# The opening of a fused loop rearranged: coefficient weighting, one join, one product and the degree matmuls change engine or place

### Which function is being tuned?

```python
h = x @ W
agg = jnp.einsum('ben,bnf->bef', alpha, h)
beta = jax.nn.sigmoid((h @ a_gn)[:, None, :] + (agg @ a_ge)[:, :, None])
all_he = beta[..., None] * h[:, None, :, :] + (1.0 - beta[..., None]) * agg[:, :, None, :]
deg = jnp.maximum(adj.sum(-1), 1.0)[:, None]
industry = jnp.einsum('nm,bmf->bnf', adj / deg, x @ W_ind)
all_he = jax.nn.elu(all_he)
...
coefs1 = jax.nn.softmax(logits2, axis=-1)
g = jnp.einsum('bne,benf->bnf', coefs1, all_he)
...
coefs2 = jax.nn.softmax(attn_scores(pair), axis=-1)
out = jnp.einsum('bnk,bnkf->bnf', coefs2, pair)
```

### Which lines change?

The weighting of the coefficients moves from GpSimd to VectorE, right behind the reciprocal. Pair 2 is joined by VectorE instead of GpSimd. GpSimd's product `kept` moves from behind pair 5 to behind pair 1. The copy of the high part moves between the relu and the exponential of pair 2, and the subtraction for the low part from behind the y of pair 4 to behind the y of pair 3. The degree matmuls, in pieces of 5, 6 and 5 in the passes 2, 3 and 4 before, become 8 in pass 3 and 8 in pass 4, so the first of them stand behind the beta spread of pair 4. TensorE gets 6 dummy matmuls in pass 1 and 3 in pass 2 (`keep_busy`: 128 x 128 by 512 columns of ones, into a bank of PSUM that is overwritten later). One wait (`v_lo`) moves ahead of the loop.

```diff
--- before.py
+++ after.py
@@ -199,7 +199,7 @@
         norm = LayerNorm(nc, k, sb, sem, None)
         block = ctx.enter_context(nc.Block())
 
-        by_vector = [PAIRS - 1]
+        by_vector = [2, PAIRS - 1]
         by_pool = [s for s in range(PAIRS) if s not in by_vector]
         FIRST_TURN = RING - 1
 
@@ -261,14 +261,11 @@
             for t in range(NT):
                 pool.dma_start(k.mask[:, t, :], a["adj"][tile(t), :]).then_inc(S["adj_in"], 16)
 
-            pool.wait_ge(S["rweight_done"], 1)
-            pool.tensor_tensor(coef_rows[:, :, :], coef_rows[:, :, :], rweight[:, :].unsqueeze(2).broadcast_to([128, NT, EDGES]),
-                               ALU.mult).then_inc(S["coef_done"], 1)
             for s in by_pool:
                 ys = y[s % RING][:, :]
                 pool.wait_ge(S["e_done"], s + 1)
                 pool.tensor_tensor(ys, ys, e[s % 4][:, :], ALU.add).then_inc(S["t_pool"], 1)
-                if s == 5:
+                if s == 1:
                     pool.wait_ge(S["coef_lo"], 1)
                     pool.tensor_tensor(kept[:, :], coef[:, :].bitcast(F32), beta_whole[:, :], ALU.mult).then_inc(S["kept_done"], 1)
                 if s == 10:
@@ -388,25 +385,26 @@
                 last = pe.matmul(beta_ps[0][:, ch], sel[:, 0, :, :].rearrange("p a c -> p (a c)"), beta[:, ch], start=True, stop=True)
             last.then_inc(S["beta_f"], 1)
             pe.wait_ge(S["lg_done"], 1)
+            pe.wait_ge(S["v_lo"], 1)
             for s in range(PAIRS + 5):
                 if s + 1 < PAIRS:
                     wait(pe, S["y_done"], s)
                     spread(beta_ps[(s + 1) % 2], s + 1, beta, S["beta_f"])
+                if s == 1:
+                    keep_busy(pe, g_ps[:, 0:512], ones, 6)
+                if s == 2:
+                    keep_busy(pe, g_ps[:, 0:512], ones, 3)
                 if s == 2:
                     pe.wait_ge(S["coef_done"], 1)
                     pe.wait_ge(S["th_done"], 2)
                     for t in range(NT):
                         last = pe.transpose(coef_ps[0:EDGES, tile(t)], coef_rows[:, t, :], k.ident[:, :])
                     last.then_inc(S["coefT_f"], 1)
-                    pe.wait_ge(S["ones_set"], 2)
-                    pe.wait_ge(S["v_lo"], 1)
+                if s == 3:
                     pe.wait_ge(S["adjT_in"], 16 * NT)
-                    degrees(0, range(5))
-                if s == 3:
-                    degrees(0, range(5, NT))
-                    degrees(1, range(3))
+                    degrees(0, range(NT))
                 if s == 4:
-                    degrees(1, range(3, NT)).then_inc(S["deg_f"], 1)
+                    degrees(1, range(NT)).then_inc(S["deg_f"], 1)
                 if s == 5:
                     pe.wait_ge(S["deg_row_done"], 1)
                     for t in range(NT):
@@ -540,6 +538,9 @@
                 ys, es = y[s % RING][:, :], e[s % 4][:, :]
                 act.wait_ge(S["y_done"], s + 1)
                 act.activation(ys, ys, ACT.Relu, bias=agg[:, 1, s:s + 1], scale=-1.0).then_inc(S["w_done"], 1)
+                if s == 2:
+                    act.wait_ge(S["coefT_f"], 1)
+                    act.activation(coef[0:64, :], coef_ps[0:EDGES, :], ACT.Copy).then_inc(S["coef_hi"], 1)
                 act.wait_ge(S["w_done"], s + 1)
                 if s >= 4:
                     joined(act, s - 4)
@@ -547,9 +548,6 @@
                 if s == 0:
                     act.wait_ge(S["lg_less"], 1)
                     act.activation(coef_rows[:, :, :], coef_rows[:, :, :], ACT.Exp).then_inc(S["coef_exp"], 1)
-                if s == 2:
-                    act.wait_ge(S["coefT_f"], 1)
-                    act.activation(coef[0:64, :], coef_ps[0:EDGES, :], ACT.Copy).then_inc(S["coef_hi"], 1)
                 if s == 4:
                     act.wait_ge(S["deg_f"], 1)
                     act.activation(deg_row, g_ps[0:1, :], ACT.Copy).then_inc(S["deg_row_done"], 1)
@@ -690,7 +688,10 @@
                     dve.reduce_sum(weight[:, :], coef_rows[:, :, :], axis=AX_X).then_inc(S["weight_done"], 1)
                     dve.wait_ge(S["weight_done"], 1)
                     dve.reciprocal(rweight[:, :], weight[:, :]).then_inc(S["rweight_done"], 1)
-                if s == 4:
+                    dve.wait_ge(S["rweight_done"], 1)
+                    dve.tensor_tensor(coef_rows[:, :, :], coef_rows[:, :, :], rweight[:, :].unsqueeze(2).broadcast_to([128, NT, EDGES]),
+                                      ALU.mult).then_inc(S["coef_done"], 1)
+                if s == 3:
                     dve.wait_ge(S["coef_hi"], 1)
                     dve.tensor_tensor(coef[64:128, :], coef_ps[0:EDGES, :], coef[0:64, :].bitcast(F32), ALU.subtract).then_inc(S["coef_lo"], 1)
                 if s == 5:
```

### What does the profiler show before the change?

How to read it: one execution, slowest core, us unless ns; L and a number is a source line. 1 busy time by engine, 2 the same in 40 slices (tenths; PEclk the granted TensorE clock), 3 DMA queues, 4 the chain that set the end, 5 groups by cost and what they waited for, 6 DMA issues and landing times. The chain is left out here.

```text
span 456.4 us, 6465 instructions; the slowest of 8 cores (454.6 to 456.4 us)
## 1 busy us (share of the span) xinstructions
PE 413.4 (91%) x2240; PEld 317.4 (70%) x2242; DVE 362.2 (79%) x580; ACT 325.8 (71%) x508; POOL 215.2 (47%) x182
## 2 busy tenths in 40 slices
PE   6968889989989999999999999999999994989993
PEld 4635578667866787878788787878875773844782
DVE  6768969999758989999898989989955976864512
ACT  4586898999647888878788878878854872485231
POOL 3658998999016053445443453545513403184201
PEclk9979999999979999999999999999999997899998
DMA  5996400000000211101101212102100000000001
GB/s 104 259 213 134 88 2 1 0 1 0 2 0 0 25 23 25 22 12 15 25 23 25 24 25 23 15 11 24 24 1 1 1 0 1 1 1 1 0 1 23
DMA packets 13955, 13.43 MB, mean 29 GB/s; under 512 B 8482, under 2 KB 9698, under 8 KB 13922
## 3 DMA queue, kind: packets, MB, share of 16 engines
q1 hardware_dynamic: 11618, 6.72, 9.6%
q0 software_dynamic: 2304, 6.29, 6.3%
HBM read 14.82 MB, written 0.29 MB: 33 GB/s over the span
## 5 line engine op out<-in xcount | busy, mean ns | idle before, releaser
L1087 DVE TENSOR_TENSOR heads_PTl<-heads_T_ps,heads_PTh 128x512 fp32r<-128x512 f32 x128 | 83.7, 687 | 10.1 <-ACT heads_PTh L982 10.1
L1082 DVE CUSTOM_DVE_ANT_0 heads_neg<-layer_S_ps,program_mask 128x1024 f32<-128x1024 f32 x64 | 77.9, 1220 | 9.9 <-PE layer_S_ps L884 9.1
L982 ACT ACTIVATE heads_PTh<-heads_T_ps 128x512 fp32r<-128x512 f32 x128 | 69.1, 589 | 22.0 <-PE heads_T_ps L896 21.8
L991 ACT ACTIVATE heads_P<-heads_neg,heads_nmax 128x1024 f32<-128x1024 f32 x64 | 74.1, 1157 | 12.9 <-DVE heads_nmax L1082 10.5
L270 POOL TENSOR_TENSOR first_y<-first_y,first_e 128x1024 f32<-128x1024 f32 x31 | 73.4, 2398 | 4.4 <-ACT first_e L546 3.9
L884 PE MATMUL layer_S_ps<-heads_x_cols,heads_y_st 128*128 128x512 f32 x256 | 70.7, 399 | 3.2 <-DVE heads_y_st L1045 2.6
L896 PE MATMUL heads_T_ps<-program_ident,heads_P 128*128 128x128 f32 x512 | 68.4, 274 | 1.9 <-DVE heads_PTl L1087 1.9
L896 PEld LDWEIGHTS heads_T_ps<-program_ident,heads_P 128*128 128x128 f32 x512 | 59.4, 141 | 12.8 <-DVE heads_PTl L1087 4.9
L884 PEld LDWEIGHTS layer_S_ps<-heads_x_cols,heads_y_st 128*128 128x128 f32 x256 | 47.1, 188 | 18.5 <-DVE heads_y_st L1045 5.6
L907 PE MATMUL heads_O_ps<-heads_PTh,heads_x_rows 128*128 128x512 f32 x128 | 56.6, 442 | 0.0
L907 PE MATMUL heads_O_ps<-heads_PTl,heads_x_rows 128*128 128x512 f32 x128 | 50.6, 395 | 0.0
(11 more groups left out here) (392 smaller groups left out, 780.4 us busy)
## 6 DMA issues: line engine op xcount, KB each, us to landing
program_adjT<-in_adjT_dram POOLq DMA_DIRECT2D x8, 512.0 KB, 10.2
heads_rB<-row_dram SPq DMA_DIRECT2D x14, 256.0 KB, 4.5
program_mask<-in_adj_dram POOLq DMA_DIRECT2D x8, 256.0 KB, 19.9
program_wT<-in_WhT_dram SPq DMA_DIRECT2D x2, 256.0 KB
program_w_twice<-in_L_gnn_Wh_dram SPq DMA_DIRECT2D x2, 256.0 KB
program_x<-in_x_dram SPq DMA_DIRECT2D x1, 256.0 KB, 3.5
first_y<-in_HT_dram SPq DMA_DIRECT2D x1, 256.0 KB, 5.3
first_y<-in_xT_dram SPq DMA_DIRECT2D x1, 256.0 KB, 6.3
```

What stands on the lines that cost most here:

```text
L982: act.activation(PTh[n % 4][:, :], t_bank(t_item(n // 8, n % 8))[:, :], ACT.Copy).then_inc(pt_hi, 1)
L991: act.activation(P[c % 2][:, i % 4, :], neg[i % 2][:, :], ACT.Exp, bias=nmax[:, i % 2, :], scale=-1.0, accum_out=den[c % 2][:, i % 4:i % 4 ...
L1082: dve.tensor_tensor_reduce(neg[i % 2][:, :], S_ps[r % 2][:, :], k.mask[:, i, :], -1.0, 3.0e38, ALU.add, ALU.min, nmax[:, i % 2, :]).then_i ...
L1087: dve.tensor_tensor(PTl[n % 4][:, :], t_bank(t_item(n // 8, n % 8))[:, :], PTh[n % 4][:, :].bitcast(F32), ALU.subtract).then_inc(pt_lo, 1)
```

### How fast was the old version?

| what | value |
|---|---|
| time, median of 3 runs (lowest, highest) | 459.13 us (458.38, 459.2) |
| profiled execution, its own time | 458.1 us |
| its span, the slowest of 8 cores | 456.4 us (454.6 to 456.4 us over the cores) |
| busy: PE, DVE, ACT, POOL | 91%, 79%, 71%, 47% |
| y (L680 DVE), mean of one | 1276 ns |
| product (L715 DVE), mean of one | 1214 ns |
| join (L270 POOL), mean of one | 2398 ns |
| weighting of the coefficients (L265 POOL), start and duration | 27.54 us, 1.04 us |
| subtraction of the row maxima (L686 DVE), same shape as the weighting | 0.69 us |
| copy of the coefficients' high part (L552 ACT), start and duration | 30.78 us, 1.00 us |
| subtraction for the low part (L695 DVE), start and duration | 34.87 us, 1.22 us |

### What happened to the run time?

Change in run time: +0.38%.

The changed kernel takes 460.19 us (median of 14 runs) against 458.12 us for the kernel before in the same runs: a ratio of 1.0038, 95% interval 1.0026 to 1.0049. It is slower.

What follows compares the result with a forecast made beforehand. The loop's opening was taken as bound by a chain through all engines; ScalarE's 3 x 1.15 + 3 x 1.06 + 1.00 us from 29.45 to 37.2 brought the seventh y 1.3 us earlier, hence 457.9 us, range 456.9 to 459.0.

Steps and rivals of the forecast that it cites:

- VectorE pays 0.69 us plus one join of about 1.2 us, both inside what was idle time: Opening of the first layer's loop: coefficient division (0.69 us) and one join (about 1.2 us) fit in VectorE's idle time.
- The chain that the forecast summed: Loop opening: ScalarE runs without a gap from 29.45 to 37.2 us, so the seventh y comes 1.3 us earlier.
- VectorE's own work fits below that chain: Loop opening: VectorE's low part, y, join, first product and y end at 37.9 us, without delaying ScalarE's chain.
- That TensorE's clock was worth something: Loop opening: clock at half from about 26 us slows TensorE's transposes and degree matmuls; nine dummy matmuls fill its gap.
- The clock falls in spite of the dummy matmuls: Loop opening, strongest way to slower: degree matmuls at 0.43 us each, degree row at 39.5, time 460.0 us; slower had chance 0.07.
- So the gain is kept, with some tenths lost to new meetings: Behind the opening: order holds up to the wait for the turns at 59.50 us, keeping the 1.3 us less some tenths.

### Why was the prediction wrong?

The prediction was 457.9 us, faster by 1.2 than the 459.13 then on record; measured was a ratio of 1.0038 (1.0026 to 1.0049), 460.19 against 458.12 us. Two causes together make it, one in the loop and one in the seam behind it.

**"VectorE pays 0.69 us plus one join of about 1.2 us, both inside what was idle time": this step failed first.** They took 1.51 and 2.34 us, 1.96 us more together than forecast, and they were on the path: the seventh y of the loop came 19.1 to 19.3 us behind the first where 18.0 was forecast, no earlier than before (18.9 to 19.3).

The chain that the forecast summed was not the one that failed. ScalarE copied the degree row 14.98 us behind the first y, 14.8 by the forecast and 16.1 before (the forecast's terms add up to 37.1 and not to its 37.2, which changes nothing). What did not hold is that VectorE's own work fits below that chain: its first product ended at 37.60 us, TensorE's coefficient spread waited for it until 37.65, and the degree row's transposes behind that spread started at 38.78, a microsecond after the row was there.

The reason is GpSimd. Both VectorE operations read two tensors from SBUF and were issued while GpSimd ran one of its own, and they ended 0.56 and 1.09 us after GpSimd's end, which is 0.13 us less each than they take alone. With GpSimd made to stand aside for them they took 0.69 and 1.22 us, the seventh y came 17.33 us behind the first, the loop (from the first y to the last gate matmuls) was 1.84 us shorter than that of the changed kernel, and the kernel took 458.46 us. The Trainium skill, "SBUF — State Buffer", section "Who interferes with whom", states that a VectorE instruction with two inputs in SBUF contends with a GpSimd instruction that reads SBUF, and that the one that came second is blocked until the first is done. The traces agree: GpSimd's `kept` ended at 35.38 us, VectorE's join issued at 34.13 ended at 36.47, 1.09 after it. The forecast took VectorE's cost from rows in which its second operand lies in PSUM or GpSimd stands still. The trace of the kernel before already had such a meeting, at the end of the loop, where VectorE joins the last pair:

```profile
110.74 1.32 DVE L709 TENSOR_TENSOR first_y<-first_y,first_e 128x1024 f32<-128x1024 f32 x1
...
110.92 2.05 POOL L278 TENSOR_TENSOR program_x<-program_x,first_total_x 128x512 f32<-128x512 f32 x1
```

GpSimd's operation, issued inside VectorE's join, took 2.05 us, where GpSimd's weighting of that shape had taken 1.04.

**That TensorE's clock was worth something was right, but not in this kernel.** With the nine dummy matmuls alone added to the kernel before, the clock stays full in the opening, the fifth y comes at 31.36 and not at 33.55, and the loop is 1.97 us shorter. That is more than all of the change gives with GpSimd aside (100.37 us against 101.91, 1.54 shorter). In the changed kernel the path goes through VectorE instead: with and without the dummies its loop is 102.21 and 102.20 us long.

**"The clock falls in spite of the dummy matmuls", named as the strongest way to slower at 460.0 us, is not what made it slower.** The time is close to that by luck. On the slowest core the granted clock stayed at 1.00 over the windows from 26 to 32 us that had 0.63 and 0.50 before. It was at half in the opening on one core of eight, from 28.5 to 31.9 us, and there the seventh y came 19.11 us behind the first, as on the others. It fell from 39.0 to 40.5 us on four cores, where the eighth y then came about a microsecond late, and those four loops are 102.4 to 102.6 us long against 101.9 to 102.0 on the others; that is the whole 0.30 us by which the mean loop is longer than before.

**"So the gain is kept, with some tenths lost to new meetings": this step failed too, and it decides the sign.** Behind the loop lies a seam, from the last gate matmuls of the first layer to the first score matmul of the heads: small matmuls, transposes and a wait of TensorE at the change of layers, in which the clock fell on every core. How long it stays at half there goes with how long the seam takes, on all 40 core traces of five kernels with the same code in it (the kernel before, the changed one, the changed one without its dummies, the kernel before with them, and the changed one with GpSimd aside):

| half clock in the seam | seam |
|---|---|
| 3.4 us | 11.1 to 11.2 us |
| 6.8 us | 12.0 to 12.4 us |
| 10.2 us | 12.7 to 13.1 us |
| 13.7 us | 14.1 us |

Before, all cores were in the first two rows; in the changed kernel five of eight are in the last two, the slowest in the last. The same instructions show what half clock costs: the last eight gate matmuls took 1.83 us at half and 1.02 at full clock. The seam grew by 0.87 us on average and by 1.7 on the longest (14.15 against 12.43), and since the time is that of the slowest of eight cores, it counts the longest. With 20 dummy matmuls in the seam of both kernels no core of the changed one was over 3.4 us at half clock and one core of the other was at 6.8, and the mean cores lay 0.54 us apart where they had lain 1.42 apart. With the changed kernel's nine dummies taken out the kernel took 459.07 us with the same loop: about half of its loss is theirs (ratio 1.0020, 1.0009 to 1.0031, so the half is rough), and lies in the seam. With them alone in the kernel before, 1.97 us of loop were won and the time was the same (458.12 against 458.02; the mean core gained 0.8 us, the slowest 0.15).

Which row a core falls into goes with the moment of the fall against the program. Before, the fall came 0.6 to 1.4 us after the start of the last gate matmuls on all eight cores; in the changed kernel from 0.7 us ahead of it to 1.7 behind, with the dummies alone from 1.6 ahead to 1.8 behind, with GpSimd aside from 1.7 ahead to 2.0 behind, in the changed kernel without the dummies 0.3 to 1.0 behind. Of these kernels the two whose clock falls near 26 us on every core are the ones with the narrow spread. In the kernel before, the program waits there for TensorE at half clock, so a core whose clock falls later in the opening is also later in what follows: with the fall 3.2 us behind the first y the seventh y came 18.88 us behind it, with the fall 4.4 us behind it came at 19.32, and the others stand nearly in that order; with the dummies alone it is 17.1 on all of them. The Trainium skill, "TensorE: Matmul & The Clock Gate", Part 1, states that the chip's look at TensorE's activity runs freely and does not restart with the kernel. The traces agree with it so far as the fall comes at other times on each core (25.2 to 27.0 us in the kernel before). That this tie of the opening to the clock is what made the seam of before benign is not shown. It is inferred from one profiled execution of each kernel, and three of the kernels speak against it: in the changed kernel without its dummies the spread is narrow, though the seventh y came at 19.1 on every core whenever the clock had fallen; in the kernel before with dummies in the seam alone, whose opening is the same, the fall came 2.5 to 4.4 us behind the first y, and in the seam it came from 1.2 us ahead of the last gate matmuls to 1.8 behind, and on four cores not at all; with dummies in opening and seam it came 0.7 to 1.7 us behind on all eight, though the clock had not fallen in the opening. Why the changed kernel's half-clock stretches are longer stays open: the tie, or the mere shift in time.

The main cause, then: two VectorE operations moved beside GpSimd stood blocked by it, took 1.94 us longer together than with GpSimd aside, and spent the opening's gain (loop 102.21 us with them blocked, 100.37 with GpSimd aside, 101.91 before); and the half-clock stretch behind the loop was longer, which made that seam 0.87 us longer on the mean core and 1.7 on the longest, so the kernel ended slower and not the same.

### What carries over to other kernels?

Before work goes from GpSimd to VectorE, look at what GpSimd does at that moment: by the two operations measured here, one with two SBUF inputs beside it is to be costed as the rest of GpSimd's instruction plus about its own time (0.13 us less here), and a free slot for it is one in which both engines are free. Look too at what TensorE's program has behind the product that such an operation delays. Read a gain in one stage together with the granted clock of the next seam on all cores, not on the slowest alone, since the slowest of eight was here the one that met the longest half-clock stretch. Dummy matmuls shortened the loop here only where its path waited for TensorE (1.97 us against none), and in both kernels the seam behind them was longer.

### What did the runs show that was not expected?

- VectorE's weighting and join took 1.51 and 2.34 us beside GpSimd and 0.69 and 1.22 us without it, while the y with one input in PSUM took 1.28 us in either case. GpSimd was held in turn: its join issued at 35.34 us, while VectorE's join ran until 36.47, and the next two took 8.19 us together, where three take 7.12 without such a meeting.
- Nine dummy matmuls shortened a loop by 1.97 us and the kernel by nothing (ratio 0.9990, 0.9979 to 1.0001): the seam behind grew from 11.98 to 12.99 us.
- The time at half clock in the seam was 3.4, 6.8, 10.2 or 13.7 us on each of 40 cores, and the seam about 1 us longer from one to the next.
- With 20 dummy matmuls in the seam the kernel before took 461.74 us and the changed one 460.33: the order turned around, by one core in each run of the first (459.8 to 460.2 us, where the other seven were at 457.3 or below); in its profiled run that core's clock had fallen early.
